# Scores of a decoder layer's cross attention from high parts and rests; first experts' weights loaded after the last scores

## The chip, the cores and the metric

One core of one Trainium2 chip runs the kernel. The metric is the device time of one execution in microseconds (us), the median of several runs. The engines are TensorE (PE in the rows; PEld is its loading of weights), VectorE (DVE), ScalarE (ACT), GpSimd (POOL) and SyncE (SP), which issues most DMAs. Each engine works through its own program in order and waits on semaphores that others raise.

## The reference

One pre-norm decoder layer on x of 4 batches x 512 rows x 256, in float32:

```
x = x + attn(layernorm(x))          # input product, silu, a decaying scan over batches, output product, tanh
x = x + xattn(layernorm(x), ctx)    # per batch: 512 x 512 scores, mask, softmax, times V
x = x + ffn(layernorm(x))           # shared gate/up/down + 8 experts, top 2 per row
```

In xattn, `Q = xn @ Wq.T + bq`, `K = ctx @ Wk.T + bk`, `V = ctx @ Wv.T + bv` and `softmax(Q K.T / 16) V`, where a true mask entry takes a score out.

## The kernel before, in words

The rows are handled in 16 tiles of 128 (4 per batch, `t` is a batch, `g` a tile). Five stages follow each other.

**First stage, batches 0 to 3 (PE L1031 to L1074).** For each batch: first norm, 8 transposes to xn0T (`first_turn`), input product (banks 2 and 3), silu on ACT (`silu_u`), scan on DVE (`sum_h`), output product (banks 6 and 7), bias on DVE (`sum_z`, L671), tanh on ACT, the add to x on POOL (`first_stage`, L400), the second norm: statistics on DVE (`second_stats`), the power -1/2 on POOL (`root`, L393), then `query_norm` on DVE (L641) into xn1. One batch later xn1 is turned (`query_turn`) and multiplied by w_qk = Wq.T Wk (`query`, banks 2 and 3; for the last batch 6 and 7), and ACT adds a bias per partition (`query_bias`, L458). So the scores are products of these queries with the raw context ctxT, and a constant per row (`constant`, L686, DVE) goes into the mask fill. `value(t, half)` makes V. Each turned pair of banks is copied out in two halves, one by ACT (L453), one by DVE (L661), written xn0T[:, 0] and xn0T[:, 1]. In the loop over t = 1 to 3 (PE L1064, ACT L478, DVE L724) TensorE does: first_turn(t), value(t+1, 0), input_product(t), value(t+1, 1), query_turn(t-1), out_product(t), query(t-1). For t = 3 there is no value product. input_product(t) waits from t = 2 on for s_q >= 2t - 2 (L999), since the queries' products of two batches before lie in the same banks.

**Attention, 16 steps (PE L1077 to L1124, ACT L512 to L546, DVE L748 to L822).** Step g on PE: turn the probabilities of tile g, scores of tile g + 2, router product of tile g - 2, probabilities times values of g (`pv`), turn of the finished row g - 1:

```python
def scores(g):
    b, q = g // QT, g % QT
    sum_over(bank[g % 2][:, :], [(cols(qT_featT[b], c, q), ctxT[b][:, c, :]) for c in range(DC)]).then_inc(s_sc, 1)
```

Both operands are float32; the profile shows two matmul records for each f32 matmul, so four for one score tile. On ACT a step is: copy of the turned probabilities (L502, on which `pv` waits), exp of the next tile (L497), copy of the turned row (L508, L509), mask fill (L492). On DVE: residual (L772) and statistics, softmax front with mask and maximum (L755), the normalised row (L641), a row constant (L686). The turned rows, featT, are kept in the tile that held the batch's queries (qT_featT). Ahead of the loop come scores(0), scores(1), then the last batch's query_turn and query. ACT splits the shared weights (L527) in its third step.

**Shared feed-forward, routing and sending of rows (PE L1126 to L1192, L1234 to L1236).** The shared products already run as three f32r products: a high part (copied to f32r by ACT) and a rest (subtracted by DVE) of weights and of features. DVE works out the routing; POOL sends 32 tiles of rows to expert slots by indirect DMA (L424). Meanwhile ACT splits the experts' weights (`weights_high`, L560) and DVE takes the rests (L909), one expert at a time.

**Experts, 39 slot tiles (PE L1246 to L1275).** Six f32r matmuls each for gate and up, turns, f32 down products; POOL adds each tile to the sums in DRAM (L433). **Last**, one DMA copies the sums to the output.

**SP's queue (L276 to L367)** is an order written by hand: inputs and early weights; the filling of the slots; the loads of experts 0 to 2 when the values of batches 0 to 2 are done (L309 to L311; two DMAs of 512 KB each, `load_gate_up`); mask tiles 0 and 1; expert 3; the other mask tiles, each when a fill has been read; then, when the last value product is done (s_pv), experts 4 to 7; then the down weights and the experts' rows.

SBUF is laid out by hand. ew_gu[0] (experts 0 to 3) and ew_gu[1] (4 to 7; it also holds xn1 and v) lie where ew_rest comes later; `early`, `ctx_late`, `qT_featT` and `feat_rest` lie where ew_high comes later.

Of the kernel before, what the change touches and what calls it, by code (L numbers as in the profile page):

```python
# [39 lines left out]
def decoder_layer(nc, a, out):  # L40
    ctx = ExitStack()
    with ctx:  # L42
# [25 lines left out]
        with ExitStack() as before_rest:  # L68
            ew_gu = [before_rest.enter_context(nc.sbuf_tensor(f"ew_gu{i}", [P, E // 2, GU], F32)) for i in range(2)]
        ew_rest = sb("ew_rest", [P, E, GU], F32R)  # L70
# [3 lines left out]
        with ExitStack() as before_high:  # L74
# [3 lines left out]
            early = sb_before("early", [P, 5 * DC * D + DC * S])  # L78
            ctx_late = sb_before("ctx_late", [P, B - 1, DC * S])
            sb_before("gap0", [P, E // 2 * GU - 5 * DC * D - B * DC * S])  # L80
            with ExitStack() as raw:
# [3 lines left out]
                qT_featT = [sb_raw(f"qT_featT{t}", [P, DC, S]) for t in range(B - 1)]  # L85
# [4 lines left out]
                qT_featT.append(sb_raw(f"qT_featT{B - 1}", [P, DC, S]))  # L90
# [31 lines left out]
        ctxT += [ctx_late[:, t - 1, :].rearrange("p (c n) -> p c n", c=DC) for t in range(1, B)]  # L122
        rows = rows_all[:, :].rearrange("p (t d) -> p t d", t=NT)
# [40 lines left out]
        with nc.sbuf_tensor("mask_fill", [P, 2, S], F32) as mask_fill:  # L164
# [54 lines left out]
        s_vp, s_v, s_qp, s_q = (  # L219
            sem(n) for n in ("v_product", "v_made", "q_product", "q_made"))  # L220
# [56 lines left out]
        def _(sp):  # L277
# [43 lines left out]
            load_gate_up(sp, B - 1)  # L321
            for g in range(2, NT):
                stage(g)

# [118 lines left out]
        def _(act):  # L443
# [61 lines left out]
            def row_copy(g):  # L505
# [3 lines left out]
                nc.scalar.activation(qT_featT[g // QT][:, :, g % QT * P:(g % QT + 1) * P], turned,  # L509
# [20 lines left out]
            def feat_split(t):  # L530
                nc.scalar.activation(feat_high[:, :, :], qT_featT[t][:, :, :], ACT.Copy).then_inc(s_fh, 1)

            for g in range(2, NT - 2):
# [83 lines left out]
        def _(dve):  # L617
# [55 lines left out]

            def second_stats(t):
# [635 lines left out]
```

## Time and profile before

| what | value |
|---|---|
| median of 3 runs (lowest to highest) | 456.05 us (455.33 to 456.05) |
| the profiled execution, its own time | 456.61 us |
| its span, first to last instruction | 454.8 us |
| busy PE / PEld | 423.5 us (93%) / 334.9 us (74%) |
| busy DVE / ACT / POOL | 225.3 us (50%) / 153.2 us (34%) / 131.1 us (29%) |
| DMA | 45.25 MB, 99 GB/s on the mean |

The profile shows one execution. A timeline row gives the start in us, the length, engine and line, the operation with output and inputs, the shape, how many instructions were merged, and in brackets the idle time of the engine just before, with the engine and line that ended it. Lengths of matmuls overlap in a stream; the distance between starts is what one costs. A line can be that of a helper: L973 is every product, L641 every norm, L393 every power.

### The profile page before, as it was taken

The page shows a single profiled execution, that of the slowest core. Times are in us where ns is not written, and L with a number is a line of the kernel's source. Part 1 is how long each engine was busy: PE and PEld are TensorE (multiplying, and loading weights), DVE is VectorE, ACT ScalarE, POOL GpSimd, SP SyncE. Part 2 cuts the span into 40 slices and gives each one's busy share as a digit, 9 for nine tenths or more (in the row PEclk, how much of TensorE's full clock was granted, in tenths as well). Part 3 has the DMA queues.
Part 4 walks back from the last instruction along what each step waited for, and adds up shares of the span by engine and source line. Part 5 has one row for each costly group of instructions (what it writes and reads, how often), then busy time and mean ns, then how long its engine had stood idle before and what let it go on. Part 6 is the DMA issues. An engine that isn't in the chain of part 4 may idle for free.

```text
span 454.8 us, 6489 instructions
## 1 busy us (share of the span) xinstructions
PE 423.5 (93%) x1978; PEld 334.9 (74%) x1979; DVE 225.3 (50%) x555; ACT 153.2 (34%) x289; POOL 131.1 (29%) x125
## 2 busy tenths in 40 slices
PE   3999999899999999999999999999999999999960
PEld 3786655467777778787878888888888888888850
DVE  4388765488787758447364433333333333333310
ACT  3112333655555561614342332222222222222210
POOL 3032332011010102788701333322233222332230
PEclk9999999999999999999999999999999999999995
DMA  7999330000000091524573323233232332333225
GB/s 232 386 333 316 123 105 0 17 14 17 13 18 6 1 342 43 188 89 163 186 254 106 58 46 59 48 50 56 48 58 47 50 54 46 58 47 49 32 23 196
DMA packets 37461, 45.25 MB, mean 99 GB/s; under 512 B 3360, under 2 KB 30752, under 8 KB 37408
## 3 DMA queue, kind: packets, MB, share of 16 engines
q1 hardware_dynamic: 30144, 35.62, 24.5%
q0 software_dynamic: 7152, 9.34, 12.5%
q8 instruction: 13, 0.21, 0.2%
q14 instruction: 8, 0.07, 0.1%
q10 hardware_dynamic: 144, 0.00, 0.0%
HBM read 28.24 MB, written 18.82 MB: 103 GB/s over the span
## 4 chain that ended last, share of the span: by engine, by line
PE 59%; issue 19%; POOL 9%; DVE 6%; DMA 2%; ACT 2%; POOLq 1%; DVEq 0%; SPq 0%
PE bank L973 50%; POOL slot_in L424 8%; PE bank L1225 4%; PE bank L1204 2%; PE bank L1155 2%; PE bank L980 1%; DVE work L641 1%; DMA x<-in_x 1%; POOL rs L393 1%; DMA slot_in<-rows_all,slot 1%; DVE st L628 1%; ACT L550 1%; DMA work<-slot_in 0%; DVE work L828 0%; POOLq L42 0%
## 5 line engine op out<-in xcount | busy, mean ns | idle before, releaser
L433 POOL DMA_INDIRECT sums<-work x39 | 62.0, 1590 | 155.4 <-ACT work L592 153.0
L947 DVE COPY work<-bank 128x512 f32<-128x512 f32 x39 | 27.0, 692 | 103.5 <-PE bank L1225 103.5
L973 PE MATMUL bank<-ew_down,work 128*128 x312 | 73.8, 379 | 0.9 <-DVE work L947 0.9
L973 PE MATMUL bank<-ew_high,row_high 128*128 x156 | 71.7, 460 | 0.0
L973 PEld LDWEIGHTS bank<-ew_down,work 128*128 128x128 f32 x312 | 59.0, 189 | 10.6 <-issue 1.1
L973 PE MATMUL bank<-ew_high,row_rest 128*128 x156 | 61.9, 397 | 0.0
L973 PE MATMUL bank<-ew_rest,row_high 128*128 x156 | 61.5, 394 | 0.0
L592 ACT ACTIVATE work<-bank,work 128x256 f32<-128x256 f32 x39 | 18.5, 474 | 115.8 <-PE bank L973 109.9
L393 POOL TENSOR_TENSOR rs<-mv,minus_half 128x1 f32<-128x1 f32 (+1 forms) x24 | 17.5, 730 | 111.9 <-DVE mv L636 111.9
L424 POOL DMA_INDIRECT slot_in<-rows_all,slot x32 | 38.7, 1209 | 27.3 <-DVE rows_all L895 17.9
L943 DVE TENSOR_TENSOR work<-work,bank 128x512 f32<-128x512 f32 x39 | 26.8, 688 | 19.2 <-PE bank L973 19.2
L585 ACT ACTIVATE work<-bank 128x512 f32<-128x512 f32 x39 | 23.4, 599 | 32.7 <-PE bank L973 32.7
L973 PEld LDWEIGHTS bank<-ew_high,row_rest 128*128 128x128 f32 x156 | 29.3, 188 | 6.8
L973 PEld LDWEIGHTS bank<-ew_rest,row_high 128*128 128x128 f32 x156 | 29.5, 189 | 4.6
L973 PEld LDWEIGHTS bank<-ew_high,row_high 128*128 128x128 f32 x156 | 29.5, 189 | 4.5
L973 PE MATMUL bank<-ew_gu,work 128*128 128x256 f32 x128 | 31.5, 389 | 0.5 <-ACT work L502 0.2
L973 PE MATMUL bank<-work,early 128*128 128x512 f32 x64 | 29.1, 597 | 2.7 <-DVE work L661 2.7
L1155 PE MATMUL bank<-sh_down,work 128*128 128x256 f32 x128 | 29.1, 383 | 0.9 <-DVE work L828 0.8
L1155 PEld LDWEIGHTS bank<-sh_down,work 128*128 128x128 f32 x128 | 23.8, 190 | 5.6 <-DVE work L828 2.6
L973 PE MATMUL bank<-feat_high,sh_high 128*128 128x512 f32 x64 | 26.5, 413 | 1.2 <-DVE work L828 1.0
L973 PEld LDWEIGHTS bank<-ew_gu,work 128*128 128x128 f32 x128 | 23.2, 190 | 4.2 <-ACT work L502 1.3
L973 PE MATMUL bank<-feat_high,sh_rest 128*128 128x512 f32 x64 | 25.3, 395 | 0.0
(144 smaller groups left out, 640.8 us busy)
## 6 DMA issues: line engine op xcount, KB each, us to landing
slot_in<-pad_row SPq DMA_DIRECT2D x1, 5031.0 KB, 26.8
work<-slot_in SPq DMA_DIRECT2D x39, 129.0 KB, 2.1
ew_gu<-in_gate_w SPq DMA_DIRECT2D x8, 512.0 KB, 7.8
ew_gu<-in_up_w SPq DMA_DIRECT2D x8, 512.0 KB, 8.9
ew_down<-in_down_w SPq DMA_DIRECT2D x8, 512.0 KB, 4.3
x<-in_x SPq DMA_DIRECT2D x4, 512.0 KB, 8.3
sums<-x SPq DMA_DIRECT2D x4, 512.0 KB, 3.6
ctx_late<-in_ctxT SPq DMA_DIRECT2D x3, 512.0 KB, 8.8
```

The source lines that it names most:

```text
L393: nc.gpsimd.tensor_tensor(rs[:, 0:m], mv[:, :, 1], minus_half[:, 0:m], ALU.pow).then_inc(s_rs, 1)
L424: nc.gpsimd.indirect_dma_start(out=slot_in, out_offset=bass.IndirectOffsetOnAxis(ap=slot[:, k, n:n + 1], axis=0), in_=rows[:, n, :], in_of ...
L433: nc.gpsimd.indirect_dma_start(out=sums, out_offset=bass.IndirectOffsetOnAxis(ap=slot_row[r][:, D:D + 1].bitcast(I32), axis=0), in_=ex_y[: ...
L550: nc.scalar.activation(sh_act[i % 2], bank[2 + i % 2][:, :], ACT.Silu).then_inc(s_sact, 1)
L585: nc.scalar.activation(ex_act[:, par, :], bank[1 + par][:, :], ACT.Silu).then_inc(s_eact, 1)
L592: nc.scalar.activation(ex_y[:, par, :], bank[6 + par][:, 0:D], ACT.Copy, scale=slot_row[r][:, D + 1:D + 2]).then_inc(s_ey, 1)
L943: tt(ex_hid[:, par, :], ex_act[:, par, :], bank[3 + par][:, :], ALU.mult).then_inc(s_ehid, 1)
L947: nc.vector.tensor_copy(ex_hidT, bank[5][:, :].rearrange("p (a b) -> p a b", a=IC)).then_inc(s_ehTc, 1)
L973: ins = mm(dst, lhsT, rhs, start=(n == 0), stop=(n == len(pairs) - 1))
L1155: ins = mm(bank[down_bank(t, q)][:, 0:D], cols(sh_hid, i, q), sh_down[:, i, :], start=(i == 0), stop=(i == IC - 1))
L1204: ins = nc.tensor.transpose(bank[0][:, c * P:(c + 1) * P], slot_row[r][:, c * P:(c + 1) * P], ident[:, :])
L1225: ins = nc.tensor.transpose(bank[5][:, c * P:(c + 1) * P], ex_hid[:, par, c * P:(c + 1) * P], ident[:, :])
```

## The change

Queries and contexts are split like the shared weights, and a score tile becomes six f32r matmuls instead of two f32 ones.

- ACT's query_bias writes q_high (f32r), and raises s_qh. DVE's new `query_rest(t)` makes q_rest from the same bank, two instructions of 128x512, and raises s_q. What waited for s_q on PE now waits for DVE.
- ACT's `context_high(t)` copies ctxT[t] (128x1024) to f32r, DVE's `context_rest(t)` subtracts, writing the rest over ctxT[t]. Batches 0 and 1 are split in the first stage at t = 3, batches 2 and 3 in attention steps 3 and 7.
- For t = 1 and 2 ACT makes both halves of xn0T; for t = 3 DVE keeps one.
- q_high and q_rest (8 tiles of 128x1024) take the place of ew_gu[0]. So experts 0 to 3 are loaded only when the last scores are done (s_sc), in a row, ahead of SP's wait for the last value product.
- featT has tiles of its own, since the queries no longer lie there.

```diff
@@ layout
+            q_high, q_rest = ([before_load.enter_context(nc.sbuf_tensor(f"{n}{t}", [P, DC, S], F32R)) for t in range(B)]
+                              for n in ("q_high", "q_rest"))
...
+            ctx_rest = [sb_before(f"ctx_rest{t}", [P, DC, S], F32R) for t in range(B)]
...
+        ctx_high = [feat_rest[2], feat_rest[3], q_high[0], q_rest[0]]
@@ sync
-            for t in range(1, B):
-                sp.wait_ge(s_vp, 2 * t)
-                load_gate_up(sp, t - 1)
...
             stage(0)
             stage(1)
-            load_gate_up(sp, B - 1)
             for g in range(2, NT):
                 stage(g)
+            sp.wait_ge(s_sc, NT)
+            for e in range(E // 2):
+                load_gate_up(sp, e)
 
             sp.wait_ge(s_pv, NT)
@@ scalar
-                    nc.scalar.activation(qT_featT[t][:, c, :], bank[at + c][:, :], ACT.Identity,
-                                         bias=a_c[:, c:c + 1]).then_inc(s_q, 1)
+                    nc.scalar.activation(q_high[t][:, c, :], bank[at + c][:, :], ACT.Identity,
+                                         bias=a_c[:, c:c + 1]).then_inc(s_qh, 1)
+
+            def context_high(t):
+                if t < 2:
+                    act.wait_ge(s_vp, 2 * t + 2)
+                else:
+                    act.wait_ge(s_sc, QT)
+                nc.scalar.activation(ctx_high[t][:, :, :], ctxT[t], ACT.Copy).then_inc(s_ch, 1)
...
             for t in range(1, B):
                 copy_turned(xn0T[:, 0, :], 0, s_x0T, 2 * t + 1, s_x0Ta)
+                if t + 1 < B:
+                    copy_turned(xn0T[:, 1, :], 1, s_x0T, 2 * t + 2, s_x0Tv)
+                else:
+                    context_high(0)
                 silu_u(t)
                 copy_turned(xn1T[:, 0, :], 0, s_x1T, 2 * t - 1, s_x1Ta)
+                if t + 1 == B:
+                    context_high(1)
                 tanh(t)
...
                 if g + 3 < NT:
                     fill((g + 3) // 2, (g + 3) % 2)
+                if g in (3, 7):
+                    context_high(g // QT + 2)
@@ vector
+            def query_rest(t, at=2):
+                for c in range(DC):
+                    dve.wait_ge(s_qh, 2 * t + c + 1)
+                    nc.vector.scalar_tensor_tensor(out=q_rest[t][:, c, :], in0=bank[at + c][:, :],
+                                                   scalar=a_c[:, c:c + 1], in1=q_high[t][:, c, :],
+                                                   op0=ALU.add, op1=ALU.subtract).then_inc(s_q, 1)
+
+            def context_rest(t):
+                dve.wait_ge(s_ch, t + 1)
+                nc.vector.tensor_tensor(ctx_rest[t][:, :, :], ctxT[t], ctx_high[t][:, :, :],
+                                        ALU.subtract).then_inc(s_cr, 1)
...
             for t in range(1, B):
                 more = t + 1 < B
-                copy_turned(xn0T[:, 1, :], 1, s_x0T, 2 * t + 2, s_x0Tv)
+                if not more:
+                    copy_turned(xn0T[:, 1, :], 1, s_x0T, 2 * t + 2, s_x0Tv)
+                if t >= 2:
+                    if t == 2:
+                        dve.wait_ge(s_ac, 1)
+                    query_rest(t - 2)
                 query_norm(t - 1)
...
+                else:
+                    context_rest(0)
                 copy_turned(xn1T[:, 1, :], 1, s_x1T, 2 * t, s_x1Tv)
                 sum_z(t)
+                if not more:
+                    context_rest(1)
                 second_stats(t)
+            query_rest(B - 2)
             dve.wait_ge(s_bw, 1)
-            dve.wait_ge(s_ac, 1)
             for g in range(QT):
                 constant(g)
...
+                if 2 * pair + par in (3, 7):
+                    context_rest((2 * pair + par) // QT + 2)
...
             softmax_front(0, 1, 0)
+            query_rest(B - 1, at=6)
@@ tensor
-                sum_over(bank[g % 2][:, :], [(cols(qT_featT[b], c, q), ctxT[b][:, c, :]) for c in range(DC)]).then_inc(s_sc, 1)
+                if q == 0:
+                    pe.wait_ge(s_q, 2 * b + 2)
+                    pe.wait_ge(s_cr, b + 1)
+                sum_over(bank[g % 2][:, :], [p for c in range(DC) for p in (
+                    (cols(q_high[b], c, q), ctx_high[b][:, c, :]),
+                    (cols(q_high[b], c, q), ctx_rest[b][:, c, :]),
+                    (cols(q_rest[b], c, q), ctx_high[b][:, c, :]))]).then_inc(s_sc, 1)
```

## Rows read from the trace of the kernel before

**Rows 1.** Windows, attention steps: length; busy us of PE, PEld, DVE, ACT, POOL; PEclk, DMA, GB/s

```profile
101.00:153.00 52.00, 51.81 (x254) 38.11 (x253) 40.03 (x149) 29.03 (x69) 6.17 (x12) 1.00 0.04 12
```

**Rows 2.** Timeline of one attention step (start us, us, engine, line, operation)

```profile
128.11 0.38 PE L1096 MATMUL bank<-ident,work 128*128 128x128 f32 x2
...
128.41 0.48 DVE L772 SCALAR_TENSOR_TENSOR work<-bank,row_inv,x 128x256 f32<-128x256 f32 x1 [0.95 <-PE bank L973]
...
128.53 0.38 ACT L508 ACTIVATE work<-bank 128x256 f32<-128x256 f32 x1 [1.33 <-PE bank L1096]
...
128.77 1.88 PE L973 MATMUL bank<-ctx_late,qT_featT 128*128 128x512 f32 x4
...
129.69 0.60 ACT L502 ACTIVATE work<-bank 128x512 f32<-128x512 f32 x1
...
130.49 0.51 PE L973 MATMUL bank<-router,work 128*128 128x8 f32 x4
...
130.85 1.97 PE L973 MATMUL bank<-ew_gu,work 128*128 128x256 f32 x8
...
132.66 0.38 PE L1096 MATMUL bank<-ident,work 128*128 128x128 f32 x2
```

**Rows 3.** Timeline, last batch of the first stage, up to input product 3

```profile
64.88 1.02 POOL L393 TENSOR_TENSOR rs<-mv,minus_half 128x4 f32<-128x4 f32 x1 [1.48 <-DVE mv L636]
...
65.00 0.69 DVE L661 COPY work<-bank 128x512 f32<-128x512 f32 x1 [0.20 <-PE bank L980]
...
65.79 3.67 PE L973 MATMUL bank<-work,early 128*128 128x512 f32 x8 [0.83 <-DVE work L661]
```

**Rows 4.** Timeline, end of the first stage: residual, norm, turn

```profile
74.49 1.27 POOL L400 TENSOR_TENSOR x<-work,x 128x512 f32<-128x512 f32 x1 [8.60 <-ACT work L469]
...
74.79 0.69 DVE L671 TENSOR_TENSOR work<-bank,bias_out 128x512 f32<-128x512 f32 x1 [1.03 <-PE bank L973]
...
76.22 1.27 POOL L400 TENSOR_TENSOR x<-work,x 128x512 f32<-128x512 f32 x1 [0.45 <-ACT work L469]
...
80.51 1.38 DVE L641 TENSOR_SCALAR ew_gu<-x,mv,rs 128x256 f32<-128x256 f32 x4
...
82.03 1.07 PE L980 MATMUL bank<-ident,ew_gu 128*128 128x128 f32 x8 [0.42 <-DVE ew_gu L641]
```

**Rows 5.** Timeline, PE, expert stage: first of six f32r matmuls, and what follows them

```profile
299.74 0.48 PE L973 MATMUL bank<-ew_high,row_high 128*128 x1
...
301.22 1.89 PE L973 MATMUL bank<-ew_down,work 128*128 x8
```

**Rows 6.** Timeline, PE, third attention step: a router product and its wait

```profile
98.24 0.61 PE L973 MATMUL bank<-router,work 128*128 128x8 f32 x4 [0.45 <-ACT work L508]
```

**Rows 7.** Groups by line and form: busy us, mean ns | idle before

```profile
L665 DVE SCALAR_TENSOR_TENSOR work<-work,decay 128x512 f32<-128x512 f32 x8 | 6.0, 747 | 4.8 <-ACT work L464 4.8
...
L807 DVE TENSOR_TENSOR feat_rest<-qT_featT,feat_high 128x1024 fp32r<-128x1024 f32 x4 | 4.9, 1217 | 0.0
...
L531 ACT ACTIVATE feat_high<-qT_featT 128x1024 fp32r<-128x1024 f32 x4 | 4.2, 1050 | 0.0
```

**Rows 8.** Timeline, batches 1 and 2 of the first stage

```profile
35.40 3.67 PE L973 MATMUL bank<-work,early 128*128 128x512 f32 x8 [0.99 <-DVE work L661]
...
40.15 0.75 DVE L665 SCALAR_TENSOR_TENSOR work<-work,decay 128x512 f32<-128x512 f32 x1
...
40.32 1.44 POOL L393 TENSOR_TENSOR rs<-mv,minus_half 128x4 f32<-128x4 f32 x1 [4.56 <-DVE mv L636]
...
49.45 0.17 DVE L636 TENSOR_SCALAR mv<-mv 128x4 f32<-128x4 f32 x1
...
51.00 0.59 PE L973 MATMUL bank<-work,early 128*128 128x512 f32 x1
```

**Rows 9.** Page, part 2: GB/s that the DMA engines moved, in 40 slices of 11.4 us

```profile
GB/s 232 386 333 316 123 105 0 17 14 17 13 18 6 1 342 43 188 89 163 186 254 106 58 46 59 48 50 56 48 58 47 50 54 46 58 47 49 32 23 196
```

**Rows 10.** Timeline, ACT: the first split of an expert's weights

```profile
183.80 1.90 ACT L560 ACTIVATE ew_high<-ew_gu 128x2048 fp32r<-128x2048 f32 x1
```

More of the change, by code:

```diff
@@ L69, in decoder_layer @@
             ew_gu = [before_rest.enter_context(nc.sbuf_tensor(f"ew_gu{i}", [P, E // 2, GU], F32)) for i in range(2)]
+        with ExitStack() as before_load:
+            q_high, q_rest = ([before_load.enter_context(nc.sbuf_tensor(f"{n}{t}", [P, DC, S], F32R)) for t in range(B)]
+                              for n in ("q_high", "q_rest"))
         ew_rest = sb("ew_rest", [P, E, GU], F32R)
@@ L76, in sb_before @@
                 return before_high.enter_context(nc.sbuf_tensor(name, shape, dt))
-            early = sb_before("early", [P, 5 * DC * D + DC * S])
-            ctx_late = sb_before("ctx_late", [P, B - 1, DC * S])
+            with ExitStack() as before_split:
+                early = before_split.enter_context(nc.sbuf_tensor("early", [P, 5 * DC * D + DC * S], F32))
+                ctx_late = before_split.enter_context(nc.sbuf_tensor("ctx_late", [P, B - 1, DC * S], F32))
+            sb_before("under_early", [P, 5 * DC * D])
+            ctx_rest = [sb_before(f"ctx_rest{t}", [P, DC, S], F32R) for t in range(B)]
             sb_before("gap0", [P, E // 2 * GU - 5 * DC * D - B * DC * S])
@@ L83, in sb_raw @@
                     return raw.enter_context(nc.sbuf_tensor(name, shape, dt))
-                qT_featT = [sb_raw(f"qT_featT{t}", [P, DC, S]) for t in range(B - 1)]
+                featT = [sb_raw(f"featT{t}", [P, DC, S]) for t in range(B - 1)]
                 mask_tile = sb_raw("mask_tile", [P, 2, S], U8)
@@ L89, in decoder_layer @@
                 sh_gu = sb_raw("sh_gu", [P, 2, DC * I])
-                qT_featT.append(sb_raw(f"qT_featT{B - 1}", [P, DC, S]))
+                featT.append(sb_raw(f"featT{B - 1}", [P, DC, S]))
             feat_rest = [sb_before(f"feat_rest{t}", [P, DC, S], F32R) for t in range(B - 1)]
@@ L218, in decoder_layer @@
         s_up, s_u, s_h = (sem(n) for n in ("u_product", "u_made", "h_made"))
-        s_vp, s_v, s_qp, s_q = (
-            sem(n) for n in ("v_product", "v_made", "q_product", "q_made"))
+        s_vp, s_v, s_qp, s_qh, s_q, s_ch, s_cr = (
+            sem(n) for n in ("v_product", "v_made", "q_product", "q_high_made", "q_rest_made", "ctx_high_made",
+                             "ctx_rest_made"))
         s_wT, s_wkp, s_wqp, s_spread, s_fold, s_m, s_ac, s_bw, s_c = (
@@ L508, in row_copy @@
                 nc.scalar.activation(rowT, turned, ACT.Copy).then_inc(s_rTc, 1)
-                nc.scalar.activation(qT_featT[g // QT][:, :, g % QT * P:(g % QT + 1) * P], turned,
+                nc.scalar.activation(featT[g // QT][:, :, g % QT * P:(g % QT + 1) * P], turned,
                                      ACT.Copy).then_inc(s_feat, 1)
@@ L530, in feat_split @@
             def feat_split(t):
-                nc.scalar.activation(feat_high[:, :, :], qT_featT[t][:, :, :], ACT.Copy).then_inc(s_fh, 1)
+                nc.scalar.activation(feat_high[:, :, :], featT[t][:, :, :], ACT.Copy).then_inc(s_fh, 1)
             for g in range(2, NT - 2):
```

2 lines of the change are left out of this document (1 added, 1 removed).

## The prediction, on record before the changed kernel ran

> **What bounds the kernel now.** I read the table of windows first. In the attention stage TensorE is busy for 51.81 of 52.00 us [rows 1], so there its own work sets the pace; what it saves there is worth its full time until another engine is the last to arrive. The timeline of one attention step shows the order. From one turn of a finished row (L1096) to the next are 4.55 us, and TensorE's rows follow without a gap: two turns (0.66), scores from 128.77 to 130.49 (1.72), router product (0.36), the product of probabilities and values (1.81). VectorE is idle for 0.95 us ahead of its residual (L772), ScalarE copies the turned probabilities (L502) from 129.69, and the value product that needs that copy starts at 130.85 [rows 2]. So ScalarE has about 0.5 us to spare there and VectorE 0.95.
>
> Ahead of attention it is different: at the last batch TensorE stood for 0.83 us before its input product, released by a VectorE copy (L661) [rows 3], and later for 0.42 us before the turn of the last normalised queries, released by VectorE's norm (L641) [rows 4]. VectorE is in order, so whatever is put ahead of those two instructions moves the whole rest of the kernel.
>
> **The change part by part.** The sum runs against the profiled execution (456.61 us, span 454.8 us); its terms are then put on the median of the runs shown, 456.05 us, which lies 0.56 us lower.
>
> *Scores.* Two f32 matmuls (four records) become six f32r ones. Six f32r of the same width in the expert stage took from 299.74 to 301.22, 1.48 us with the slower first one [rows 5]. So a score tile falls from 1.72 to 1.48 us, 0.24 less. Not all 16 tiles count. Scores 0 and 1 run while TensorE waits for the norm anyway [rows 4]. Scores 2 to 4 run ahead of a chain in which ScalarE, busy with the shared weights, ends last (TensorE idle 0.45 us, released by L508) [rows 6]; about 0.1 us comes through there. Scores 5 to 15 are in steady steps: 11 x 0.24. Together -2.7 us. Bounds: none, if another engine takes over the step, and 14 x 0.24 = -3.4 us.
>
> *Context splits in the attention loop.* context_high(2) and (3) are two ScalarE copies of 128x1024 to f32r; the same form takes 1.05 us [rows 7]. They stand after a mask fill and ahead of the next copy of the turned probabilities. That copy starts 1.16 us after ScalarE's row copy, ends 0.6 us later, and the value product starts 2.32 us after the row copy, 2.08 with shorter scores [rows 2]. With 1.0 us more (the next copy overlaps the last of the 1.05) the copy ends at 1.16 + 1.0 + 0.6 = 2.76, so TensorE stands 0.7 us, twice: +1.4 us. Bounds 0.6 and 1.05 each. Queued behind on ScalarE is the next exponential, which has that much room. The VectorE halves, context_rest(2) and (3), 1.22 us each [rows 7], come at the end of VectorE's step: its 0.95 us of idle time and the 0.7 us for which TensorE is late hold them. Without that cover they would cost 0.3 us each.
>
> *Moved copies and query_rest(0).* For batches 1 and 2 the second copy of the turned rows goes to ScalarE. At batch 1 the wait that it ends, 0.99 us [rows 8], goes. But it is given back at batch 2: query_rest(0) can start only when VectorE's statistics end (49.45 plus 0.17), takes two scalar_tensor_tensor of 0.75 us [rows 7], which overlap by 0.09, so ends near 51.0, and input product 2, which now waits for s_q from VectorE, started at 51.00 [rows 8]. What is late next is the same product, at the same time: 0 us, between -0.5 and +0.3.
>
> *query_rest(1).* At the last batch VectorE still copies (65.00 to 65.69), then does the two instructions of query_rest(1), 1.3 us, and only then is s_q high enough for input product 3, which started at 65.79 [rows 3]. TensorE has no value product of a further batch to put there. Queued behind the wait are silu, the scan, the output product, tanh, the residual and the second norm, all in one chain. +1.3 us; bounds 0.5 (should VectorE reach them earlier) and 1.5.
>
> *context_rest(0) and (1), context_high(0) and (1).* The ScalarE parts stand where ScalarE waits for TensorE: hidden. context_rest(0), 1.22 us, lies in the output product's time: hidden. context_rest(1) follows sum_z (the row at 74.79) and precedes the second statistics, in the time of tanh and of GpSimd's second add (76.22, 1.27 us) [rows 4]. Time alone hides it. But it reads two SBUF tensors while GpSimd adds two. Where VectorE's L665, also with two SBUF inputs, ran at 40.15, GpSimd's power op begun at 40.32 took 1.44 us; the same op beside a copy out of PSUM took 1.02 us [rows 8, 3]. So I let them exclude each other: context_rest(1) could start 0.6 us after the row at 74.79, waits for the first add's end (74.49 + 1.27), runs to 77.0, and the second add starts there instead of at 76.22: +0.7 us on the chain. Bounds 0 and 1.2 (the whole instruction). The Trainium skill, page "SBUF — State Buffer", section "Who interferes with whom", says that a VectorE instruction with two SBUF inputs and a GpSimd instruction that reads SBUF lock each other out in the order in which they come; by it the term is the 0.7, without it 0, and the trace's 1.44 against 1.02 agrees.
>
> *query_rest(2).* It stands between the second statistics of the last batch and the four constants, after which the norm starts at 80.51. Its row has no idle time ahead of it, so VectorE's own work, not GpSimd's power op, sets its start. 1.3 us more on VectorE makes the norm, the turn (82.03) and the last query product 1.3 us later [rows 4]: +1.3 us, bounds 0.8 and 1.5. query_rest(3) falls into VectorE's wait for the first value product: 0.
>
> *Loads.* Eight 512 KB loads leave the early stage for SP's wait on the last scores. On SP they no longer precede mask loads, and they come ahead of the wait for the last value product, behind which are the other eight. No engine instruction ahead of attention waited for them. The last scores end inside the window of [rows 1], so by 153 us; 4 MB at the 342 GB/s of the slice in which the other half moves now [rows 9] take 12 us, to 165 us, and the second half queues behind it, to 177 us. The first split of an expert's weight starts at 183.80 [rows 10]: 0, with 18 us of cover for the first four experts. GpSimd's queue is not touched.
>
> Sum: -2.7 + 1.4 + 0 + 1.3 + 0.7 + 1.3 = +2.0 us: 458.6 us for an execution like the profiled one, 458.0 us on the median.
>
> **The rivals.**
> - *Faster.* VectorE's two query_rest pairs and the lock could cost nothing, if VectorE reached them while it would have waited. Then -2.7 + 1.4 = -1.3 us, 454.7 us. The place is the two waits of [rows 3, 4]; it decides when these three terms come to less than 1.3 us together. For it speaks that VectorE is idle for 0.2 us before the copy at 65.00 [rows 3]; against it that both pairs are written ahead of the instruction on which TensorE waits. Chance 0.13.
> - *No change.* No lock, and ScalarE's copies fit in their spare time: -2.7 + 0.2 + 1.3 + 1.3 = +0.1 us, 456.1 us. Chance 0.16.
> - *Clock.* With the norm later and scores 0 and 1 shorter, TensorE stands about 3 us before the turn at 82.03, where it now stands for 0.42 us [rows 4]. Should it come back at the lower of its two levels (1.2 of 2.4 GHz), the turn (1.07 us, [rows 4]) and the last query product (as long as its like at 65.79, 3.67 us, [rows 3]) would take up to twice as long; I put +2.7 us, since it would rise again on the way: 460.7 us. Against it: the granted clock is full in the row of the attention window [rows 1], and no wait in these rows lasts longer than 1 us, so they show no such gap either way. The Trainium skill, page "TensorE: Matmul & The Clock Gate", section "HAM oscillation — how this bites in real kernels", says that idle time between bursts of matmuls brings the half rate back. Chance 0.07.
> - *The loads come late*, or the change's other part does not do what it says: if the first 4 MB took three times as long, they would end near 189 us, and the split at 183.80 [rows 10] would wait 5 us; TensorE has shared products to do meanwhile, so I put 3 us of it on the end: 461 us. Chance 0.03.
>
> **How the numbers follow.** The forecast, terms near those above, has 0.61. A measurement of this kernel tells some 0.2%, 0.9 us, from no change. The forecast and the last two rivals are slower: 0.71; the second rival is the same: 0.16; the first is faster: 0.13. The range leaves out most of the first rival and the top of the last two: the low end is the forecast with its small bounds (no lock, -3.4 for the scores, 1.2 for ScalarE, 0.5 and 0.8 for the two pairs, -0.5 at batch 2: -1.4, of which I take -0.6, since all at once is unlikely), 455.4 us; the high end has the forecast's large bounds (1.5 + 1.5 + 1.2 + 2.1 + 0.3 - 2.7 = +3.9), 460.0 us.
>
> **What would show it.** Right: score groups of six records in about 1.48 us and steps of 4.3 us; waits of some 2 us before input product 3 and 3 us before the last turn of queries, released by VectorE; two waits of 0.7 us for L502's counterpart; a GpSimd add lengthened or started late at the end of the front stage; weight splits that wait for no DMA. The prediction is wrong where input product 3 starts less than 0.5 us later than now, where steps stay at 4.5 us, or where ScalarE's two copies leave no gap on TensorE.

## The result, and the profile after

The changed kernel takes 461.46 us (459.85 to 461.59) against 456.05 us: ratio 1.0114, interval 1.0089 to 1.0139. That is 5.4 us slower by the medians and 5.2 by the ratio; the forecast was 2.0 us slower, 458.0 us, with a high end of 460.0. The profiled execution took 461.4 us, span 459.5.

The page of the changed kernel, part 2:

```profile
PEclk9999999898999999999999999999999999999995
...
GB/s 232 392 320 159 11 1 0 11 20 11 13 18 13 178 401 153 177 90 172 184 172 195 47 57 48 55 50 51 55 46 57 46 55 48 53 50 48 32 24 194
```

The loads moved where they were meant to (178, 401, 153 GB/s from slice 14 on [rows 9]). New is the first row, TensorE's granted clock in tenths (all 9 before, up to the last slice): two slices, both ahead of or early in attention, have an 8. TensorE's own rows there, from the timeline of the changed kernel (L1024 is now the line of every product, L1031 that of a turn):

```profile
25.83 3.62 PE L1024 MATMUL bank<-early,ctx_late 128*128 128x256 f32 x16
...
49.39 3.67 PE L1024 MATMUL bank<-work,early 128*128 128x512 f32 x8 [0.28 <-DVE q_rest L704]
...
65.62 5.37 PE L1024 MATMUL bank<-work,early 128*128 128x512 f32 x8 [2.19 <-DVE q_rest L704]
...
85.27 1.06 PE L1031 MATMUL bank<-ident,ew_gu 128*128 128x128 f32 x8 [2.82 <-DVE ew_gu L668]
87.21 5.37 PE L1024 MATMUL bank<-work,early 128*128 128x512 f32 x8 [0.87 <-DVE work L688]
94.45 1.99 PE L1024 MATMUL bank<-ew_gu,work 128*128 128x256 f32 x8
...
103.16 0.61 PE L1024 MATMUL bank<-router,work 128*128 128x8 f32 x4 [1.13 <-ACT work L533]
103.91 3.46 PE L1024 MATMUL bank<-ew_gu,work 128*128 128x256 f32 x8
109.84 1.97 PE L1024 MATMUL bank<-ew_gu,work 128*128 128x256 f32 x8
```

The same eight matmuls that took 3.67 us at 65.79 [rows 3] take 5.37 us, twice, and a value product 3.46 instead of 1.99 us. Each of the three comes soon after a wait that is new or longer: 2.19 us (0.83 [rows 3]), 2.82 us (0.42 [rows 4]), 1.13 us (0.45 [rows 6]). The windows of the changed kernel (length; busy us of PE, PEld, DVE, ACT, POOL; PEclk, the granted clock; DMA share, GB/s) show the clock:

```profile
68.00:70.00 2.00, 2.00 (x4) 0.89 (x3) 0.75 (x1) 0.69 (x1) 0.00 (x0) 0.50 0.00 0
...
82.00:85.30 3.30, 0.48 (x3) 0.09 (x3) 3.30 (x14) 1.33 (x2) 0.00 (x0) 1.00 0.12 31
...
87.00:89.00 2.00, 1.79 (x2) 0.84 (x3) 0.31 (x3) 1.61 (x3) 0.00 (x0) 0.55 0.00 0
89.00:91.00 2.00, 2.00 (x4) 0.86 (x3) 0.74 (x3) 0.10 (x1) 0.00 (x0) 0.59 0.00 0
...
105.00:107.00 2.00, 2.00 (x6) 1.58 (x5) 0.97 (x1) 0.00 (x0) 0.00 (x0) 0.50 0.00 0
```

TensorE stands from 82.4 to 85.3 (busy 0.48 of 3.30 us) with VectorE busy all the time; after that the granted clock is 0.55, near the lower of its two levels (1.2 of 2.4 GHz), while it works. In 68 to 70 and 105 to 107 it is 0.50. At the second place the clock falls only when TensorE works again: the turn at 85.27 still takes its 1.06 us. The Trainium skill, page "TensorE: Matmul & The Clock Gate", section "HAM oscillation — how this bites in real kernels", says that idle time between bursts of matmuls brings the half rate back. The three places agree in that, though their waits, 1.13 to 2.82 us, are shorter than the waits of that section's example; here the measurement decides.

To divide the loss, these further rows of the kernel before give the same points (timeline, PE):

```profile
27.48 3.62 PE L973 MATMUL bank<-early,ctx_late 128*128 128x256 f32 x16
...
89.64 1.89 PE L973 MATMUL bank<-ew_gu,work 128*128 128x256 f32 x8
...
99.00 1.99 PE L973 MATMUL bank<-ew_gu,work 128*128 128x256 f32 x8
103.56 1.97 PE L973 MATMUL bank<-ew_gu,work 128*128 128x256 f32 x8
```

| stretch, us | before | after | after, TensorE kept busy (first experiment) |
|---|---|---|---|
| batch 1's value product to input product 3 | 38.31 | 39.79 | 39.79 |
| to the last query turn | 16.24 | 19.65 | 17.96 |
| to the first attention value product | 7.61 | 9.18 | 7.49 |
| to the third one | 9.36 | 9.46 | 9.47 |
| to the fourth | 4.56 | 5.93 | 4.23 |
| to the end of the span | 351.24 | 349.66 | 349.42 |
| sum | 427.32 | 433.67 | 428.36 |

Each entry is a difference of two starts (the last one, of a start and the end of the span). The first stretch starts at the value product at 27.48 us before and 25.83 us after; what lies ahead of it holds nothing that differs by the change: in the profile of before the first f32 products came back to full pace later. Of the 6.35 us that the rest lost, 5.3 are gone in the last column, which has none of the three slow products.

### The profile page after: what moved, and what is told of

It is laid out like the page before. It is cut to its first block, busy times and chain, and to the rows that moved or that the text cites. A ratio compares the mean times of both kernels' runs of the same rounds, so it can differ in the third digit from the quotient of the medians.

```text
span 459.5 us, 6574 instructions
## 1 busy us (share of the span) xinstructions
PE 422.7 (92%) x2010; PEld 342.3 (74%) x2011; DVE 233.9 (51%) x565; ACT 157.6 (34%) x295; POOL 131.3 (29%) x125
## 4 chain that ended last, share of the span: by engine, by line
PE 55%; issue 20%; POOL 10%; DVE 8%; DMA 2%; ACT 2%; POOLq 1%; DVEq 0%; SPq 0%
PE bank L1024 47%; POOL slot_in L434 8%; PE bank L1282 4%; PE bank L1261 2%; PE bank L1212 2%; DVE work L668 1%; POOL rs L403 1%; DVE st L655 1%; POOL x L410 1%; PE bank L1031 1%; DMA x<-in_x 1%; DMA slot_in<-rows_all,slot 1%; DVE q_rest L704 1%; ACT L577 1%; DVE ew_gu L676 1%
## 5 line engine op out<-in xcount | busy, mean ns | idle before, releaser
L1024 PE MATMUL bank<-ew_down,work 128*128 x312 | 73.8, 379 | 0.9 <-DVE work L998 0.9
L1024 PE MATMUL bank<-ew_high,row_high 128*128 x156 | 71.7, 460 | 0.0
L1024 PEld LDWEIGHTS bank<-ew_down,work 128*128 128x128 f32 x312 | 59.0, 189 | 10.6 <-issue 1.1
L1024 PE MATMUL bank<-ew_high,row_rest 128*128 x156 | 61.9, 397 | 0.0
L1024 PE MATMUL bank<-ew_rest,row_high 128*128 x156 | 61.5, 394 | 0.0
L1024 PE MATMUL bank<-work,early 128*128 128x512 f32 x64 | 32.5, 656 | 3.3 <-DVE q_rest L704 2.5
L1024 PE MATMUL bank<-ew_gu,work 128*128 128x256 f32 x128 | 33.1, 403 | 1.7 <-ACT work L527 1.4
L1024 PEld LDWEIGHTS bank<-ew_high,row_rest 128*128 128x128 f32 x156 | 29.3, 188 | 6.8
L1024 PEld LDWEIGHTS bank<-ew_rest,row_high 128*128 128x128 f32 x156 | 29.5, 189 | 4.6
L1024 PEld LDWEIGHTS bank<-ew_high,row_high 128*128 128x128 f32 x156 | 29.5, 189 | 4.4
L1024 PEld LDWEIGHTS bank<-ew_gu,work 128*128 128x128 f32 x128 | 24.0, 197 | 5.5 <-ACT work L527 2.6
L1024 PE MATMUL bank<-feat_high,sh_high 128*128 128x512 f32 x64 | 26.5, 413 | 1.2 <-DVE work L879 1.0
L1024 PEld LDWEIGHTS bank<-work,early 128*128 128x128 f32 x64 | 13.0, 210 | 18.1 <-issue 18.0
```

Of the source, the lines that this page charges most:

```text
L1024: ins = mm(dst, lhsT, rhs, start=(n == 0), stop=(n == len(pairs) - 1))
```

## The experiments

The edits are shown shortened. All times stand beside runs of the kernel before on the same chip; its medians there were 455.6 to 456.0 us, so the changed kernel, by its ratio, stands at 460.8 on that scale.

**1. TensorE kept busy while it waits.** Theory: the waits let the clock fall, beyond their own length. The edit adds products that nobody reads, and takes no wait away:

```
+ def keep_busy(n):
+     for _ in range(n): mm(bank[4], cols(w1["w_v"], 0, 0), ctxT[B - 1][:, 0, :])
+ keep_busy(2)   # ahead of input product 3
+ keep_busy(3)   # ahead of the last query_turn
+ keep_busy(1)   # ahead of the third step's route
```

> The changed kernel with six more f32 products of 512 columns, whose output nobody reads, put where TensorE otherwise stands: two ahead of the last batch's input product, three ahead of the last query turn, one ahead of the third step's router product. Nothing else changes and no wait is taken away. Theory (standing lets the granted clock fall, three times, 1.7 + 1.6 + 1.4 us): the input product, the last query product and the third step's value product run at their full pace (3.67, 3.67 and about 2 us), and the time is 461.4 - 4.7 = 456.7 us. Rival (the falls belong to the run, not to the waits; only the waits' own length costs): the slow products stay, 461.4 us or some tenths more. Rival (TensorE's pace there is hidden behind VectorE anyway): the products run faster, the time stays at 461.4 us.

Measured: 457.06 us, ratio 1.0028 (1.0015 to 1.0041), and a mean granted clock of 0.986 to 0.988 in all twelve executions, as in the kernel before (0.987 to 0.990). Timeline (L1040 are the added products):

```profile
26.64 3.62 PE L1024 MATMUL bank<-early,ctx_late 128*128 128x256 f32 x16
...
64.08 1.88 PE L1040 MATMUL bank<-ctx_late,early 128*128 128x512 f32 x4
66.43 3.67 PE L1024 MATMUL bank<-work,early 128*128 128x512 f32 x8 [0.47 <-DVE q_rest L704]
...
81.43 2.74 PE L1040 MATMUL bank<-ctx_late,early 128*128 128x512 f32 x6
84.39 1.06 PE L1031 MATMUL bank<-ident,ew_gu 128*128 128x128 f32 x8 [0.23 <-DVE ew_gu L668]
86.33 3.67 PE L1024 MATMUL bank<-work,early 128*128 128x512 f32 x8 [0.88 <-DVE work L688]
...
91.88 1.99 PE L1024 MATMUL bank<-ew_gu,work 128*128 128x256 f32 x8
...
100.59 0.61 PE L1024 MATMUL bank<-router,work 128*128 128x8 f32 x4 [0.26 <-ACT work L533]
101.35 1.99 PE L1024 MATMUL bank<-ew_gu,work 128*128 128x256 f32 x8
...
105.58 1.97 PE L1024 MATMUL bank<-ew_gu,work 128*128 128x256 f32 x8
```

More work, 3.9 us less time (460.8 to about 457): the products are at full pace in all three places, though TensorE is released no earlier. The added products end 0.47, 0.23 and 0.26 us before the release, so they delay nothing themselves. Both rivals fall. What is left, 1.3 us over the kernel before, is the direct price of the change.

**2 to 4. One place alone.** The same edit with only its first, second or third `keep_busy` line.

```
+ keep_busy(2)   # e13: ahead of input product 3 only
+ keep_busy(3)   # e14: ahead of the last query_turn only
+ keep_busy(1)   # e15: ahead of the third step's route only
```

> The changed kernel with two unused f32 products ahead of the last batch's input product alone. Theory (each fall follows from the wait right ahead of it, and is worth up to 1.7 us in an execution that has it): no fall at the input product in any execution, the falls at the last query product and at the third step's value product stay; between the changed kernel and the one with all six products: 459.3 us or so (1.0075 of the kernel before), less where the first fall was rare anyway. Rival (the stage as a whole decides): no change, or all falls gone.

> The changed kernel with three unused f32 products ahead of the last query turn alone. Theory: the last query product at 3.67 us in every execution, falls at the input product in some executions and at the third step's value product in most; 1.7 us below the changed kernel at most, 459.2 us (1.0075). Rival (the stage as a whole decides): no change, or all falls gone, 457.1 us.

> The changed kernel with one unused f32 product ahead of the third step's router product alone. Theory: the third step's value product at about 2 us, the last query product still at 5.1 to 5.4 us; 1.7 us below the changed kernel at most, 459.2 us (1.0075), and above the 457.7 us of the kernel whose weight splits were moved, which also lost the wait. Rival: no change.

Measured: 1.0123 (1.0090 to 1.0156), 1.0060 (1.0040 to 1.0080), 1.0077 (1.0062 to 1.0093). The timeline of the second of these kernels:

```profile
66.31 3.67 PE L1024 MATMUL bank<-work,early 128*128 128x512 f32 x8 [2.19 <-DVE q_rest L704]
...
86.20 3.67 PE L1024 MATMUL bank<-work,early 128*128 128x512 f32 x8 [0.88 <-DVE work L688]
...
100.45 0.61 PE L1024 MATMUL bank<-router,work 128*128 128x8 f32 x4 [1.14 <-ACT work L533]
101.21 2.76 PE L1024 MATMUL bank<-ew_gu,work 128*128 128x256 f32 x8
```

In its trace each kernel has no fall where it is kept busy, and keeps the last two falls where it is not: here the query product is at 3.67 us, the value product behind the third wait still slow. The middle one is worth 0.54%, 2.5 us, more than the 1.7 expected at most; the last 0.37%, 1.7 us; each is known to some 0.3%. For the first the expectation (459.3 us) missed: it gained nothing that can be measured. A fall there is rare, as the execution shown tells: it has the wait of 2.19 us and no fall behind it. Of the nine kernels whose trace has that wait, in one the clock fell, in the changed kernel's. Where TensorE was left to wait 1.65 to 2.82 us for the last query turn, all nine traces show the fall; at the third place, with 1.1 us, seven of eight do.

**5. Input product 3 in banks of its own**, so that it need not wait for the rest of query 1.

```
- bank[2 + m]
+ bank[(4 if t == B - 1 else 2) + m]     # waits for s_v; query(t - 1) waits for s_q
```

> The changed kernel with the last batch's input product in banks 4 and 5, which the value products have left, so that it need not wait for VectorE's rest of batch 1's queries. Theory (the wait of 2.19 us costs 1.4 us against the kernel before, and the clock that falls behind it another 1.7 us): 461.4 - 3.1 = 458.3 us, the product's eight matmuls at 3.67 instead of 5.37 us. Rival (the slow clock there has nothing to do with the wait): 461.4 - 1.4 = 460.0 us. Rival (VectorE's own row of work sets the end of the first stage): within 0.5 us of 461.4.

Measured: 459.51 us, 1.0068 (1.0043 to 1.0093). The product runs 3.67 us after a wait of 0.83 us; the later two falls stay. Its executions spread with their mean granted clock: 455.84 us at 0.989, 458.07 to 459.51 at 0.981 or 0.982, 460.21 to 460.89 at 0.977 or 0.978, and one of 464.11 at 0.974, which the ratio leaves out. The theory's 458.3 us missed, since the fall that it priced is rare. The wait's own price (0.46%, 2.1 us, known to some 0.35%) does not contradict the 1.4 us, and an execution's time hangs on how often its clock falls.

**6. The four constants of the first scores inside the last batch.**

```
  sum_h(t, 0)
+ if not more: [constant(g) for g in range(QT)]
...
- for g in range(QT): constant(g)      # ahead of the last norm
```

> The changed kernel with VectorE's four constants of the first scores made inside the last batch, where VectorE waits for TensorE, so that the last norm comes about 1.5 us earlier and TensorE stands about 1.2 instead of 2.8 us ahead of the last query turn. Theory (the wait and the clock behind it are on the path): -1.5 us, and up to -1.6 us more if a wait of 1.2 us is too short for the clock to fall: 458.3 to 459.9 us. Rival (the constants only take the place of other work of VectorE on the path, in the last batch): 461.4 us or above.

Measured: 458.19 us, 1.0050 (1.0030 to 1.0069). Timeline:

```profile
67.01 3.67 PE L1025 MATMUL bank<-work,early 128*128 128x512 f32 x8 [2.19 <-DVE q_rest L704]
...
83.91 1.07 PE L1032 MATMUL bank<-ident,ew_gu 128*128 128x128 f32 x8 [1.17 <-DVE ew_gu L668]
85.85 3.67 PE L1025 MATMUL bank<-work,early 128*128 128x512 f32 x8 [0.88 <-DVE work L688]
```

The wait ahead of the turn shrinks from 2.82 to 1.17 us and the query product behind it is at full pace. This trace is of the fastest execution and has no fall at the third place either. The executions differ: 456.14 and 457.02 us at a clock of 0.990 and 0.989, four of 458.12 to 458.62 at 0.981, which fits a fall in those four; where it lay is not shown. So the shorter wait is shown, and that it spares the fall behind it is shown for one execution.

**7. ScalarE's high parts of contexts 2 and 3 behind the next exponential.**

```
- context_high(g // QT + 2)   # ahead of probs_copy
+ context_high(g // QT + 2)   # between exp and row_copy
```

> The changed kernel with the high parts of contexts 2 and 3 copied by ScalarE after the next step's exponentials instead of before them. Theory (each copy pushes the probabilities of one step back by 0.6 us, read from the two stalls ahead of the probabilities' turn): -1.2 us, 460.2 us, the two stalls gone. Rival (ScalarE has no slack in these steps, so the copy pushes the row copies and with them the row turns back instead): 461.4 us, the stalls moved to the row turn. The three falls of the granted clock stay in both.

Measured: 459.36 us, 1.0093 (1.0067 to 1.0118), 1.0 us less than the changed kernel but inside both intervals, so the forecast of -1.2 us is neither shown nor refuted by the time. In its trace the two stalls are gone. What they were, in the changed kernel's timeline:

```profile
113.22 1.05 ACT L478 ACTIVATE q_high<-ctx_late 128x1024 fp32r<-128x1024 f32 x1
...
114.17 0.59 ACT L527 ACTIVATE work<-bank 128x512 f32<-128x512 f32 x1
...
114.82 1.99 PE L1024 MATMUL bank<-ew_gu,work 128*128 128x256 f32 x8 [0.62 <-ACT work L527]
...
129.28 0.38 PE L1153 MATMUL bank<-ident,work 128*128 128x128 f32 x2
...
134.29 0.38 PE L1153 MATMUL bank<-ident,work 128*128 128x128 f32 x2
...
138.50 0.38 PE L1153 MATMUL bank<-ident,work 128*128 128x128 f32 x2
...
139.08 0.48 PE L1024 MATMUL bank<-q_rest,q_high 128*128 128x512 f32 x1
...
140.54 0.51 PE L1024 MATMUL bank<-router,work 128*128 128x8 f32 x4
...
142.72 0.38 PE L1153 MATMUL bank<-ident,work 128*128 128x128 f32 x2
```

A plain step is 4.22 us (138.50 to 142.72; 4.55 before [rows 2]); the one with ScalarE's copy in it is 5.01 us (129.28 to 134.29). In a plain step the six score matmuls take 1.46 us (139.08 to 140.54; 1.72 before), and the two turns ahead of them 0.58 (138.50 to 139.08; 0.66 before [rows 2]).

**8. The rest of context 1 after the last query's rests.**

```
- if not more: context_rest(1)
  query_rest(B - 1, at=6)
+ context_rest(1)
```

> The changed kernel with the rest of context 1 made after the last query's rests instead of beside GpSimd's add in the last batch. Theory (the two slow each other there, 0.5 us on the way to the last norm): GpSimd's add back from 1.75 to 1.27 us, the last norm 0.5 us earlier or more, since VectorE's own 1.4 us is out of the way too, time -0.5 to -1.5 us against the changed kernel (459.3 to 460.3 us), less if the shorter wait ahead of the last turn spares a fall of the clock. Rival (VectorE is not on the path there): no change; the add at its 1.27 us but the norm where it was.

Measured: 460.69 us, 1.0102 (1.0085 to 1.0119): not to be told from the changed kernel by its time, where 459.3 to 460.3 us were expected. The traces tell more, first the changed kernel, then this one:

```profile
76.01 1.27 POOL L410 TENSOR_TENSOR x<-work,x 128x512 f32<-128x512 f32 x1 [11.65 <-ACT work L488]
76.92 1.45 DVE L710 TENSOR_TENSOR ctx_rest<-ctx_late,feat_rest 128x1024 fp32r<-128x1024 f32 x1
77.74 1.75 POOL L410 TENSOR_TENSOR x<-work,x 128x512 f32<-128x512 f32 x1 [0.46 <-ACT work L488]
```

```profile
76.74 1.27 POOL L410 TENSOR_TENSOR x<-work,x 128x512 f32<-128x512 f32 x1 [0.46 <-ACT work L488]
...
83.78 1.06 PE L1030 MATMUL bank<-ident,ew_gu 128*128 128x128 f32 x8 [2.32 <-DVE ew_gu L668]
...
234.78 0.44 PE L1260 MATMUL bank<-ident,work 128*128 128x128 f32 x2 [2.19 <-DMA work<-slot_in]
```

GpSimd's add is back at 1.27 us, and the turn comes 17.47 us after input product 3 (at 66.31) where kernel 7, with no fall in that stretch and the rest in its old place, has 17.95: 0.48 us. Side by side both instructions were longer, 1.45 against 1.22 us [rows 7] and 1.75 against 1.27 [rows 4]. The Trainium skill, page "SBUF — State Buffer", section "Who interferes with whom", says that such a pair excludes each other in the order in which they come. By that VectorE's would run after the first add, 77.28 + 1.22 = 78.50, and the second add after it, to 79.77; they ended at 78.37 and 79.49, so the trace agrees to within 0.3 us.

The last row is a fourth place, which none of the edits touched: ahead of the turn of the first expert's rows TensorE waits 2.19 us for a DMA, 0.77 us in the changed kernel's trace. A window of the same trace behind it:

```profile
236.00:238.00 2.00, 2.00 (x6) 1.61 (x5) 1.68 (x2) 0.00 (x0) 0.00 (x0) 0.50 0.84 205
```

The granted clock is at half there too. This execution took 462.8 us, and from the fourth attention value product to the end of the span it is 3.1 us longer than the changed kernel's (352.76 against 349.66). So falls are not bound to the first stage and attention.

**9. The shared expert's weight splits in later steps.**

```
- for i in range(2): sh_high(i)       # ahead of row_copy(0); its rests in the first steps
+ if g in (4, 5): sh_high(g - 4)      # and the rests in the fifth and sixth pair's place
```

> The changed kernel with the two halves of the shared expert's weights copied by ScalarE in the fifth and sixth attention step instead of ahead of the third step's row copy, and their rests made by VectorE later too. Theory (these copies make TensorE stand 1.13 us ahead of the third step's router product, and the third fall follows from that): -0.7 us for the wait and -1.4 us for the fall, 1.0114 to 1.007 of the kernel before, 458.7 us; the other two falls stay. Rival (the copies fill ScalarE as much in the later steps, the wait moves there): no change, 460.8 us.

Measured: 457.73 us, 1.0041 (1.0029 to 1.0053). The wait ahead of the third router product is gone and with it the fall there; the query product is still slow (5.11 us). The gain, 3.3 us, is above the 2.1 expected: by the trace the wait was worth 1.7 us and not 0.7 (7.80 us from the first to the third value product, 93.57 to 101.37, against 9.46), the fall 1.7.

**10. The rests of the queries alone**, on the kernel before (f32 scores, contexts not split, loads early; the rests go where nobody reads them).

```
+ query_rest(t): two scalar_tensor_tensor of bank[at + c], raising s_q
+ copy_turned(xn0T[:, 1]) on ScalarE where t + 1 < B; scores wait for s_q
```

> The kernel before with one part of the change alone: VectorE makes the two rests of each query batch (their output is read by nobody), TensorE's waits for the query banks and the scores' inputs go by these rests, and the copies of the turned normed rows are moved to ScalarE as in the change. Scores stay f32, contexts are not split, loads stay early. Theory (this part alone brings the waits, and the waits bring the falls of the granted clock): +1.4 (input product of the last batch) + 1.2 (last norm) and, in runs where the clock falls, +1.6 to 3.4 more: 458.2 with no fall, 460 to 461.6 with falls, against 455.6 before; the third fall, which needs the short f32r scores, is not there. Rival (the new waits in the changed kernel come from the scores and the context copies): 455.6 to 456 us, no fall.

Measured: 461.10 us, 1.0107 (1.0089 to 1.0124): this part alone brings as much loss as the whole change. Timeline:

```profile
83.50 1.06 PE L996 MATMUL bank<-ident,ew_gu 128*128 128x128 f32 x8 [1.65 <-DVE ew_gu L643]
85.44 6.71 PE L989 MATMUL bank<-work,early 128*128 128x512 f32 x8 [0.87 <-DVE work L663]
```

The wait is shorter than in the changed kernel, since f32 scores 0 and 1 last longer, and the query product is the slowest seen: 6.71 us. Input product 3 (2.19 us of wait) and the third value product (0.77 us) are at full pace.

**11, 12. The same with the unused products**, all six, then three of them.

```
+ keep_busy(2); keep_busy(3); keep_busy(1)    # e9
+ keep_busy(2); keep_busy(1)                  # e16, none ahead of route
```

> The kernel before with VectorE's rests of the queries alone, as in the run with that part, and with the six unused f32 products in TensorE's three waits. Theory (falls of the clock and delays are two separate prices; the delays are 1.4 for the last input product and 1.2 for the last norm): 455.7 + 2.6 = 458.3 us, granted clock as in the kernel before; so about 2.8 us of the 461.1 without the products were falls. Rival (the delays reach further, and the falls are little): 460 to 461 us still.

> The kernel before with VectorE's rests of the queries alone and unused f32 products in TensorE's first wait (two) and second wait (one instead of three), none ahead of the third step's router product. Theory (the rests delay by 1.5 + 1.2 us, no fall of the clock; the surplus products of the earlier run cost 1.1 us): 455.8 + 2.7 = 458.5 us. Rival (the rests cost more, in a way that the trace so far does not show): 459.5 us or above. If the one product is too little and the clock falls at the last query product, the trace shows that product above 3.67 us, and 3 us come on top.

Measured: 460.53 us, 1.0102 (1.0087 to 1.0116), and 460.62 us, 1.0100 (1.0082 to 1.0117). Both missed, in the rivals' favour. In the second trace nothing falls, and the three delays are 1.5, 1.2 and 0.3 us, 3.0 together, so 458.8 us; 1.8 us more are there. In the profiled execution 0.8 lie behind the fourth value product (352.03 us to the end of the span, 351.24 before), and 1.1 or more outside the span (460.6 us against a span of 457.5). Where these come from stays open, and so how much of kernel 10's loss its fall makes.

**13, 14. All experts' loads after the last value product**, without and with the unused products.

```
  sp.wait_ge(s_sc, NT)
- for e in range(E // 2): load_gate_up(sp, e)
  sp.wait_ge(s_pv, NT)
+ for e in range(E): load_gate_up(sp, e)
```

> The changed kernel with the loads of the first four experts also held back until the last value product, as those of the other four are. Theory (the loads have slack in the changed kernel, their place costs nothing): no change against the changed kernel, 460.8 us on the scale of these runs, and no wait of the weight splits for a DMA. Rival (loads late are part of the loss): another 3 us or so of delay shifts the splits and the first experts, 462 to 464 us.

> The changed kernel with the six unused products in TensorE's waits, and with the first four experts' loads held back until the last value product as well. Theory (the 463.5 us of the run with the loads later came from falls of the clock in the executions that have no trace; the loads themselves have slack): as with the products alone, 1.0028 of the kernel before, about 457 us. Rival (the place of the loads costs 2 to 3 us): 459 to 460 us.

Measured: 463.49 us, 1.0177 (1.0154 to 1.0199), and 457.14 us, 1.0029 (1.0018 to 1.0040). The second settles it: with TensorE kept busy the loads can be later still at no cost. In the first, the one execution with a trace took 461.09 us; the other three, 462.7 to 465.1, had a clock of 0.975 or 0.976 against its 0.981, which fits more falls; where they lay is not shown (kernel 8 has one behind attention).

**15. Five edits together** (5 to 9: own banks, constants early, order on ScalarE, the rest of context 1 and the weight splits later), nothing added. The edit is the five diffs above.

> The changed kernel with the last batch's input product in banks of its own, the four constants made inside the last batch, context 1's rest later, the high parts of contexts 2 and 3 behind the exponentials, and the splits of the shared expert's weights moved from the first attention steps to the third and fourth pair of steps. Nothing is added. Theory (the waits bring both the delays and the falls, and their prices add): 457.1 (no falls) - 1.2 - 1.5 - 0.5 - 1.0 = 452.9 us, and no or one fall of the clock (453 to 454.5 us), faster than both kernels. Rival (the delays hide each other, so that their prices do not add): 455 to 457 us. Rival (the f32r scores and splits bring the falls wherever the waits are): falls stay, 457 us and above.

Measured: 451.35 us against 455.87, ratio 0.9892 (0.9876 to 0.9909), 1.6 us below the 452.9 expected, and no fall in its trace:

```profile
64.98 3.67 PE L1030 MATMUL bank<-work,early 128*128 128x512 f32 x8 [0.83 <-ACT work L463]
...
81.40 1.06 PE L1037 MATMUL bank<-ident,ew_gu 128*128 128x128 f32 x8 [0.71 <-DVE ew_gu L672]
83.34 3.67 PE L1030 MATMUL bank<-work,early 128*128 128x512 f32 x8 [0.87 <-DVE work L692]
...
226.96 0.44 PE L1271 MATMUL bank<-ident,work 128*128 128x128 f32 x2 [2.92 <-DMA work<-slot_in]
```

The waits are down to 0.83 and 0.71 us, and the shorter scores come through: better than both kernels. The profiled execution took 453.72 us, the slowest of the five: it stands 2.92 us at the fourth place, and behind that wait the clock stays up (1.00 from 227 to 236 us).

**16. The kernel before with those two of the edits that it can take** (constants early, weight splits later).

```
+ if not more: [constant(g) for g in range(QT)]
+ if g in (4, 5): sh_high(g - 4)
```

> The kernel before with the two tidyings that do not need the change: the four constants inside the last batch, and the splits of the shared expert's weights in later attention steps. Theory (the kernel before has no such waits of TensorE, and no falls, so there is little to win): -0.5 us for the 0.45 us wait ahead of the third step's router product, 455.2 us at the least, or no change. Rival (these tidyings and not the f32r scores are what makes the version with all four edits faster than the kernel before): 452 us.

Measured: 454.98 us, 0.9981 (0.9972 to 0.9991). The tidyings alone give 0.8 us. What kernel 15 has beyond that, 3.6 us by the medians (4.1 by the ratios), is the change itself once its waits are out of the way.

## Why the prediction was wrong

The direction was right, the size was not. By the prediction's own steps, the working kernel being the first experiment's, where the clock stays up:

- *Scores*, -2.7 us: mis-sized. A step fell from 4.55 to 4.21 us, 0.34 and not 0.24, so 11 steps gave -3.7. The six matmuls took 1.46 us, near the 1.48 forecast; the other 0.08 a step came from the turns ahead of them, which the sum left as they were.
- *context_high(2) and (3)*, +1.4: 5.01 against 4.21 us, twice, +1.6.
- *Moved copies, query_rest(0)*, 0: input product 2 starts 23.56 us after batch 1's value product (49.39 - 25.83), before 23.52.
- *query_rest(1)*, +1.3: 39.79 against 38.31, +1.5.
- *context_rest(1) against GpSimd*, +0.7: +0.5 (kernel 8).
- *query_rest(2)*, +1.3: 17.47 against 16.24 with the lock out of the way, +1.2.
- *Loads*, 0: 0 (kernel 14).

Sum of these: -3.7 + 1.6 + 0 + 1.5 + 0.5 + 1.2 + 0 = +1.1 us, forecast +2.0; the first experiment's time says +1.3 (0.7 to 1.9). The mechanism of each term was found; the scores were 1.0 us off, the others 0.2 or less.

What failed is the step that set the *Clock* rival aside. It had a chance of 0.07, on the ground that no wait in the rows of before lasts longer than 1 us and so shows no such gap either way; that is no evidence against a fall behind a wait of 3 us, which the change itself makes. The place was right and its price (2.7 us) was in the span seen there (1.4 to 3.0, the turn to the first attention value product against 7.49 us with the clock up, 7.61 with f32 scores). But it also had one place too few. The third step's router product already waited for ScalarE [rows 6]; the prediction counted there what shorter scores would give (0.1 us), and not that TensorE, done earlier, would stand for 1.13 us and then run its next product at half pace for another 1.7 us. Runs 3 and 4 put 2.5 and 1.7 us on the two places: with 1.3 of direct price 5.5 us, and 5.2 to 5.4 were measured. That the rival's own 460.7 us lies so near the 461.46 measured is in part luck: it stood on a sum 0.7 to 0.9 us too high, and left out the third step.

Its last sentences named waits, steps and the lengthened add, and these all came; none of them looked at the duration of the product behind a wait, which is where the loss lay.

## What to carry to other kernels

When a change makes TensorE wait where it did not, price the matmuls behind the wait too, at the lower clock, and give that case a real chance; look also at waits that grow only because TensorE's own work got shorter. Before giving such a change up, look which other engine's instructions stand ahead of the wait and can be moved: here five moves that add no work turned 5.4 us of loss into 4.5 us of gain.

## What was not expected of the hardware

The same wait does not do the same each time: 2.19 us ahead of input product 3 was followed by a fall in one of nine traces, 2.3 to 2.8 us ahead of the query turn in all eight, and 1.65 us there in the one trace that has it. At the fourth place 2.19 us were followed by one (kernel 8) and 2.92 us were not (kernel 15). What decides is not shown. Nor is the fall's price fixed: the last query product took 5.11 to 6.71 us behind such a wait, against 3.67. And six matmuls whose result nobody reads made the kernel 3.9 us faster.
